# Two value batches' low halves on GpSimd, and two tiles' masks on VectorE in a masked attention kernel

### What does this kernel compute?

```python
def _l2norm(v):
    n = jnp.sqrt(jnp.sum(v * v, axis=-1, keepdims=True))
    return v / jnp.maximum(n, 1e-08)
# x: 4096 x 128, y: 4096 x 128, adj: 4096 x 4096 of 0 and 1, all float32
h = jnp.maximum(_layernorm(x, axis=-1), 0.0)
cos = _l2norm(h) @ _l2norm(y).T
masked = cos + (1.0 - adj) * -10000000000.0
P = jax.nn.softmax(masked, axis=-1)
return x + 0.5 * (P @ y) + 0.5 * h
```

### What was edited?

Tiles 10 and 28 leave `WALL_TILES`: GpSimd makes no absence for them, TensorE no fourth score matmul, and VectorE multiplies their exponentials with the adjacency. The low halves of value batches 2 and 7 leave VectorE: GpSimd makes y times the scale into a new buffer and subtracts the high half in a second operation. ScalarE's high halves are placed by a table: batch 2 comes at step 6 where it was 9, batch 7 at step 27 where it was 29, the others stay. TensorE waits for the low half of these two batches on a semaphore of GpSimd's.

```diff
-WALL_TILES = (6, 7, 8, 9, 10, 11, 12, 14, 15, 17, 18, 20, 22, 24, 26, 28, 30)
+WALL_TILES = (6, 7, 8, 9, 11, 12, 14, 15, 17, 18, 20, 22, 24, 26, 30)
+POOL_V = (2, 7)
+V_HI_STEPS = {5: 1, 6: 2, 13: 3, 17: 4, 21: 5, 25: 6, 27: 7}
+V_LO_STEPS = {13: 3, 17: 4, 21: 5, 25: 6}
...
+        scaled_y = sb("scaled_y", [P, BATCH, D])
...
+            def v_low(b):
+
+                done = POOL_V.index(b)
+                pool.wait_ge(v_hi_done, b + 2)
+                if done > 0:
+                    pool.wait_ge(v_low_done, done)
+                pool.tensor_scalar(scaled_y[:], batch(y_sb, b), scale_of(b * BATCH), 0.0, ALU.mult,
+                                   ALU.add).then_inc(scaled_done, 1)
+                pool.wait_ge(scaled_done, done + 1)
+                pool.tensor_tensor(batch(v, b)[:, :, D + 1:VW], scaled_y[:], batch(v, b)[:, :, 0:D],
+                                   ALU.subtract).then_inc(v_low_done, 1)
...
             absences(9)
-            absences(10)
             absences(11)
+            v_low(2)
             y_scales(4)
             to_unit(4)
...
             fold(7)
-            absences(28)
             pool.wait_ge(var_done, 1)
             pool.tensor_tensor(half_rstd[:], var4[:], neg_half[:, 0:NT], ALU.pow).then_inc(half_rstd_done, 1)
             absences(30)
+            v_low(7)
...
-                if s % BATCH == 1:
-                    if s - 1 == EARLY_TILES:
+                if s in V_HI_STEPS:
+                    b = V_HI_STEPS[s]
+                    if b * BATCH == EARLY_TILES:
                         act.wait_ge(y_scale_done, 2)
-                    v_hi(s - 1, s - 1 + BATCH)
+                    v_hi(b * BATCH, (b + 1) * BATCH)
...
-                if s % BATCH == 1 and s > BATCH + 1:
-                    v_lo(s - 1, s - 1 + BATCH, s // BATCH + 2)
+                if s in V_LO_STEPS:
+                    b = V_LO_STEPS[s]
+                    v_lo(b * BATCH, (b + 1) * BATCH, b + 2)
...
-                elif t == 1 or t % BATCH == 0:
-                    pe.wait_ge(v_ready, t // BATCH + 2)
+                elif t == 1:
+                    pe.wait_ge(v_ready, 2)
+                elif t % BATCH == 0 and t // BATCH in POOL_V:
+                    pe.wait_ge(v_low_done, POOL_V.index(t // BATCH) + 1)
+                elif t % BATCH == 0:
+                    pe.wait_ge(v_ready, t // BATCH + 2 - len([b for b in POOL_V if b < t // BATCH]))
```

More of the change, by code:

```diff
@@ L156, in build @@
         v_hi_done, v_ready = sem("v_hi_done"), sem("v_ready")
+        scaled_done, v_low_done = sem("scaled_done"), sem("v_low_done")
         ratio_done, summed_early, rescaled = sem("ratio_done"), sem("summed_early"), sem("rescaled")
```

### What did one profiled run look like?

How to read it: one execution, slowest core, us unless ns; L and a number is a source line. 1 busy time by engine, 2 the same in 40 slices (tenths; PEclk the granted TensorE clock), 3 DMA queues, 4 the chain that set the end, 5 groups by cost and what they waited for, 6 DMA issues and landing times.

```text
span 68.7 us, 1612 instructions; the slowest of 8 cores (67.2 to 68.7 us)
## 1 busy us (share of the span) xinstructions
PE 57.3 (83%) x546; PEld 39.2 (57%) x553; DVE 56.0 (82%) x136; ACT 53.0 (77%) x136; POOL 47.3 (69%) x63
## 2 busy tenths in 40 slices
PE   0099747877999999999998999999999999998400
PEld 0033313252776686678675866877786667797400
DVE  0094639989999989969999499999989999997750
ACT  5148678399789999999798699599999999972000
POOL 5805924739999329899999999999999997000000
PEclk9999999999999999999999999999999999999997
DMA  0877999999999999999971000000000000000022
GB/s 0 261 161 209 288 367 375 305 251 239 344 391 420 336 320 317 322 313 398 346 270 57 0 5 0 0 10 0 0 0 0 0 0 10 0 0 0 0 81 76
DMA packets 3464, 11.11 MB, mean 162 GB/s; under 512 B 384, under 2 KB 640, under 8 KB 3456
## 3 DMA queue, kind: packets, MB, share of 16 engines
q1 hardware_dynamic: 3456, 11.01, 49.4%
HBM read 10.75 MB, written 0.26 MB: 160 GB/s over the span
## 4 chain that ended last, share of the span: by engine, by line
POOL 33%; DVE 15%; PE 15%; issue 14%; DMA 12%; ACT 4%; SPq 1%; DVEq 1%; POOLq 0%; ACTq 0%
DMA y_sb<-y 12%; POOL unit_scale_y L232 10%; POOL unit_y L241 9%; POOL absent L252 9%; DVE w_lo L494 6%; POOL y_fold L247 4%; PE sums L658 4%; PE sums L660 3%; PE sums L661 3%; ACT w_hi L357 3%; DVE scores L487 2%; ACT scores L346 2%; POOL y_scale L257 2%; DVE result L604 1%; DVE v L449 1%
## 5 line engine op out<-in xcount | busy, mean ns | idle before, releaser
L658 PE MATMUL sums<-v,w_hi 128*128 128x129 f16 x128 | 23.4, 220 | 0.7 <-DVE sums L478 0.3
L660 PE MATMUL sums<-v,w_hi 128*128 128x128 f16 x128 | 23.5, 222 | 0.0
L661 PE MATMUL sums<-v,w_lo 128*128 128x129 f16 x128 | 23.3, 218 | 0.0
L494 DVE SCALAR_TENSOR_TENSOR w_lo<-scores,w_hi 128x512 f16<-128x512 f32 x32 | 21.9, 683 | 1.8 <-ACT w_hi L357 1.0
L357 ACT ACTIVATE w_hi<-scores 128x512 f16<-128x512 f32 x32 | 19.1, 598 | 1.3 <-DVE scores L487 1.1
L346 ACT ACTIVATE scores<-scores 128x512 f32<-128x512 f32 x32 | 19.2, 600 | 0.0
L658 PEld LDWEIGHTS sums<-v,w_hi 128*128 128x128 f16 x128 | 12.3, 96 | 3.1 <-issue 0.5
L660 PEld LDWEIGHTS sums<-v,w_hi 128*128 128x128 f16 x128 | 12.4, 97 | 2.7
L630 PE MATMUL scores<-xt_lo,yt_hi 128*128 128x512 f16 x32 | 12.1, 379 | 1.0 <-DVE xt_lo L524 1.0
L661 PEld LDWEIGHTS sums<-v,w_lo 128*128 128x128 f16 x128 | 12.7, 99 | 0.0
L627 PE MATMUL scores<-xt_hi,yt_hi 128*128 128x512 f16 x32 | 12.2, 380 | 0.6 <-DVE yt_lo L445 0.4
(11 more groups left out here) (80 smaller groups left out, 73.2 us busy)
## 6 DMA issues: line engine op xcount, KB each, us to landing
adj<-adj_t SPq DMA_DIRECT2D x16, 512.0 KB, 16.8
y_sb<-y SPq DMA_DIRECT2D x3, 512.0 KB, 12.6
y_sb<-y SPq DMA_DIRECT2D x2, 256.0 KB, 5.8
x_sb<-x SPq DMA_DIRECT2D x1, 256.0 KB, 2.6
out<-result SPq DMA_DIRECT2D x2, 128.0 KB, 1.9
```

Source lines behind the costliest of these rows:

```text
L494: dve.scalar_tensor_tensor(w_lo[:, t % W_SLOTS, :], weights_of(t), PSCALE, w_hi[:, t % W_SLOTS, :], ALU.mult, ALU.subtract).then_inc(lo_re ...
L658: pe.matmul(bank[:, o:o + ACC_W], hi, high, start=(t == 0 and j % PER_BANK == 0), stop=False, skip_group_check=True)
L660: pe.matmul(bank[:, o:o + D], hi, low, start=False, stop=False, skip_group_check=True)
L661: return pe.matmul(bank[:, o:o + ACC_W], lo, high, start=False, stop=(t == MT - 1), skip_group_check=True)
```

### How long did it take before?

| | |
|---|---|
| time, median of 3 (lowest to highest) | 70.69 us (70.21 to 71.75) |
| time of the profiled execution, its span | 70.49 us, 68.7 us |
| busy: TensorE, VectorE, ScalarE, GpSimd | 57.3, 56.0, 53.0, 47.3 us |
| TensorE busy in 20 to 28, 28 to 36, 36 to 44, 44 to 52, 52 to 60 us | 7.95, 7.95, 7.73, 7.95, 7.90 us |
| mask matmul L637 | 379 ns modelled |
| VectorE mask L487 x15, low values L449 x9 | mean 688 and 830 ns |
| GpSimd absence L252 x17, fold L247 x8 | mean 688 and 1271 ns |

### Did it help?

The edit cost 0.52% of the run time.

The changed kernel takes 70.65 us (median of 14 runs, 70.41 to 71.38) where the kernel before takes 70.28 us (median of 14). The ratio is 1.0052 with an interval of 1.0029 to 1.0074: slower by about 0.37 us, small but clear of the noise. The forecast was 0.3 us less than before.

The account below looks back on a forecast made before the run. TensorE was taken to set the pace from about 20 to 63 us. From 70.69 us, less 0.38 for the mask matmuls, plus 0.1 lost through GpSimd, came 70.4 us, range 69.7 to 71.1.

Parts of the forecast that it names:

- The gain of two mask matmuls: TensorE loses the mask matmuls of tiles 10 and 28, 0.22 us each; at most 0.38 of 0.43 us arrives.
- the stretch from 20 to 63 us as packed: TensorE sets the pace there, its work without gaps, busy 7.95 of the 8 us between 20 and 28.
- The lead of one to two microseconds: VectorE's low weights lead TensorE by one to two microseconds from about 20 to 63 us.
- GpSimd's new work: Two operations per batch, 0.7 to 1.0 and 1.1 to 1.3 us; first pair ends near 25.5, second near 57.5.
- I count 0.1 us lost: Unit scales start 0.2 to 0.6 us late, up to 0.2 us reaches the second y_scale; 0.1 us lost in all.
- The slower ending that I named: Shifted high halves and GpSimd's delay stall TensorE 0.6 us at tiles 6 to 8, second y_scale likewise: 71.5 us.

Follow-up runs that it names:

- the late half of the change alone: Against the kernel before: only batch 7's low half on GpSimd, its high half at step 27, tile 28 masked by VectorE; ratio 0.9978 (0.9949 to 1.0008).

### Why was the prediction wrong?

**The main cause.** The kernel became slower by 0.5% (70.65 against 70.28 us) because one of GpSimd's folds, the steps of its sum of all y, now holds a small VectorE operation for longer, and TensorE waits for the low weights that stand behind it. Batch 2's low half on GpSimd, with its high half moved ahead on ScalarE, makes GpSimd late at its first fold, by 0.61 us counted from the same early work. VectorE's floor of the last eight tiles' squared norms then starts together with that fold and ends with it: it takes 1.21 us instead of 0.62. From there on VectorE's queue is 0.58 us late, and so are TensorE's scores of tile 17, for which it waits 0.55 us instead of 0.22. Behind that point tile 28's saved matmul gives 0.21 us back: 0.58 - 0.21 = 0.37 us.

Three things show it. With one fold moved behind the second scale of the values (and the first one behind one more absence, the adj - 1 of a tile), the rest of the change left in, the floor ended at 33.05 instead of 33.78 us, TensorE had no gap from 36 to 44 us, and the time was 0.9889 of the kernel before. With nothing but a spare 0.6 us operation in GpSimd's queue ahead of that fold, the kernel before took 1.0078 of its time, and on seven of its eight cores the same floor took 1.20 or 1.21 us. And in the kernel before as it is, the one core whose GpSimd came late to that fold had the held floor, a wait of 0.56 us at tile 17, and an end of the main loop 0.43 us behind the other seven.

**The gain of two mask matmuls: right in price, wrong in what arrives.** I counted 0.22 us each and 0.38 us in the end. Tile 28's arrived: with the late half of the change alone the correction after the main loop began 0.22 us earlier on six of eight cores, counted from VectorE's first low weights, though the ratio of 0.9978 (0.9949 to 1.0008) does not settle a gain. Tile 10's was saved at its place, a step of 1.33 us instead of 1.55, but by tile 13 only 0.06 us of it was left and the waits at tiles 16 and 17 took the rest. I had taken the stretch from 20 to 63 us as packed. The profile before already showed 7.73 busy us of 8 between 36 and 44, and a wait of 0.22 us for low weights at 36.94. There VectorE's queue sets the pace, and what TensorE saves ahead of such a wait is given back in it. The lead of one to two microseconds that I named is that of the low weights over the sums. The scores have a nearer limit: the kernel keeps five tiles of scores, so tile 17's may start only when the low weights of tile 12 are made, and before the change they started 0.05 us after that.

**GpSimd's new work: priced right, what it delays too low.** The pair of new operations (1.01 and 1.12 us) ended at 25.71 us, near the 25.5 that I estimated. I let y's unit scales behind it start 0.2 to 0.6 us late; they started 0.96 us late. The floored norms that they need were themselves late: VectorE's low weights waited 0.49 us for ScalarE, which now made batch 2's high half first, and the square behind them took 0.82 us instead of 0.28 beside GpSimd's subtraction.

**The step that failed: "I count 0.1 us lost".** I followed GpSimd's lateness to the second y_scale alone, the scale of the later batches' values, and let at most 0.2 us reach it; 0.42 us did. And it was not this path that ended last. With the y_scale moved ahead in GpSimd's queue, VectorE's wait for it fell from 0.79 us to nothing, and the kernel still took 1.0039 (1.001 to 1.0067) of the time before, with TensorE's wait at 0.56 us. The path that I left out is a VectorE operation that meets one of GpSimd's and ends only with it; it cost 0.58 us where I counted 0.1. Moving the hold does not help either: with an absence put ahead of the first fold the floor took 0.55 us, the low values of batch 3 took 1.77 us instead of 1.00, and the ratio was 1.0088.

The Trainium skill says as much in "SBUF — State Buffer", section "Who interferes with whom": the port pair that VectorE and GpSimd share is an exclusive lock held for the whole instruction, so the loser blocks fully. The trace agrees: the floor on 128 x 8 took 1.21 us beside a fold and ended 0.03 us after it.

**The way to the other side.** The slower ending that I named, shifted high halves and GpSimd's delay that eat the lead of the low weights, is close to what happened, but at 0.4 us and not at 0.8 (71.5 against 70.69), and at tiles 16 and 17 rather than at tiles 6 to 8. That 70.65 us lies inside my range of 69.7 to 71.1 us is luck as far as the mechanism goes: a loss that I did not count and a gain that came in part nearly cancel.

**What stays open.** No run freed the floor alone: moving one fold also brought the y_scale forward, and putting an absence ahead held the next operation. The nearest to it is the one core of the kernel before, where a late GpSimd and the held floor cost 0.43 us. Whether GpSimd is late more by ScalarE's new order (the wait of 0.49 us) or by its own subtraction (0.54 us on the square) was not separated. The fold's move was not tried in the kernel before, so part of the 1.1% may not need the change.

### What carries over to other kernels?

When work moves to GpSimd, look at three things besides its idle time: what stands behind it in its queue, which VectorE operations will now overlap it, and whether the idle time found is a wait for something that the move itself delays. A saving on the busiest engine counts only from its last remaining wait on; look for small gaps in the stretch (0.22 us here) before adding up savings ahead of them. Long off-path GpSimd work, such as the folds, belongs behind the short operations that others await: moving one fold by a few places turned the loss of 0.5% into a gain of 1.1%, while only exchanging the first fold with an absence moved the hold to another operation (1.0088).

### What did the runs show of the hardware?

How much a small VectorE operation can cost beside GpSimd was not in my count: a floor of 128 x 8 took 0.55 to 1.21 us, depending on when GpSimd's operation ended, while a floor of 128 x 4 took 0.17 us where GpSimd stood idle waiting for it (25.02 us in the kernel before). The low values of batch 3 took 0.74, 1.00 or 1.77 us. Where two GpSimd operations followed each other closely, the waiting VectorE operation came in between: with one fold moved the floor ended at 33.05 us, as GpSimd's absences did (33.03), and not with the fold behind them (34.25). The hold seems to work the other way too: GpSimd's product of 128 x 512 took 1.01 us at 23.50 us, beside a low-value operation of VectorE, and 0.69 us at 56.32 us, where VectorE was idle at its start.
